# Ten hot tables instead of eight in a DLRM tower, with a short first chunk and new engine orders

**Profile.** How to read it: one execution, slowest core, us unless ns; L and a number is a source line. 1 busy time by engine, 2 the same in 40 slices (tenths; PEclk the granted TensorE clock), 3 DMA queues, 4 the chain that set the end, 5 groups by cost and what they waited for, 6 DMA issues and landing times.

```text
span 126.0 us, 2429 instructions
## 1 busy us (share of the span) xinstructions
PE 107.4 (85%) x946; PEld 89.0 (71%) x946; DVE 77.8 (62%) x145; ACT 75.3 (60%) x125; POOL 78.1 (62%) x80
## 2 busy tenths in 40 slices
PE   5939999999999979819716999799999796996992
PEld 5727686887868858619606988488898584976971
DVE  5389429999599769290479757531418943068241
ACT  7999099995997891190496269506038943375010
POOL 3888788977888887888787878787878720000000
PEclk9997699999999999986995599999999999999999
DMA  2989999996676211211121212121212110000000
GB/s 55 264 249 246 255 247 241 245 228 178 176 198 226 55 44 42 61 48 47 47 62 42 62 47 62 42 60 44 66 43 62 42 47 0 5 0 0 0 0 1
DMA packets 7415, 12.10 MB, mean 96 GB/s; under 512 B 2742, under 2 KB 3510, under 8 KB 7405
## 3 DMA queue, kind: packets, MB, share of 16 engines
q1 hardware_dynamic: 5101, 7.23, 22.2%
q0 software_dynamic: 2304, 4.72, 14.5%
HBM read 11.95 MB, written 0.00 MB: 95 GB/s over the span
## 4 chain that ended last, share of the span: by engine, by line
PE 69%; DVE 14%; issue 8%; ACT 7%; POOL 0%; POOLq 0%; DVEq 0%
PE gram L388 16%; DVE dots L687 7%; PE gram L353 6%; PE gram L355 5%; PE layer L402 4%; PE layer L398 4%; PE layer L399 4%; PE turned L370 4%; PE layer L353 3%; PE h_turned L355 3%; PE layer L355 3%; PE h_turned L353 3%; ACT hot_hi L516 3%; PE h_turned L326 3%; ACT feat_even L544 2%
## 5 line engine op out<-in xcount | busy, mean ns | idle before, releaser
L318 POOL DMA_INDIRECT rows<-in_tbl,ids_all x72 | 77.2, 1072 | 22.8 <-issue 20.7
L687 DVE COPY dots<-gram 27x224 f32<-27x224 f32 (+1 forms) x32 | 11.7, 367 | 14.9 <-PE gram L388 14.6
L668 DVE TENSOR_SCALAR onehot<-hot_ids_all,row_no 125x1024 fp32r<-125x1024 f32 x30 | 20.5, 743 | 0.0
L559 ACT COPY dots<-gram 27x224 f32<-27x224 f32 (+1 forms) x32 | 10.8, 339 | 10.1 <-PE gram L388 9.8
L653 DVE TENSOR_TENSOR hot_lo<-hot_rows,hot_hi 125x1280 fp32r<-125x1280 f32 (+1 forms) x8 | 11.3, 1412 | 7.5 <-ACT hot_hi L516 7.5
L353 PE MATMUL gram<-onehot,hot_hi 125*128 125x512 f32 x28 | 11.9, 426 | 2.6 <-DVE onehot L668 2.5
L370 PE MATMUL turned<-ident,rows 128*128 128x128 f32 x72 | 11.1, 276 | 3.3 <-DVE hot_rows L678 3.3
L370 PEld LDWEIGHTS turned<-ident,rows 128*128 128x128 f32 x72 | 8.8, 140 | 5.6 <-issue 3.5
L388 PE MATMUL gram<-hot_rows 128*64 128x54 f32 x256 | 10.5, 258 | 2.2 <-DVE hot_rows L678 2.2
L388 PEld LDWEIGHTS gram<-hot_rows 128*64 128x64 f32 x256 | 10.2, 173 | 2.9 <-issue 2.9
L388 PE MATMUL gram<-feat_even 128*64 128x54 f32 x256 | 9.4, 241 | 3.0 <-issue 3.0
(11 more groups left out here) (119 smaller groups left out, 212.3 us busy)
## 6 DMA issues: line engine op xcount, KB each, us to landing
hot_rows<-in_tbl SPq DMA_DIRECT2D x12, 280.0 KB
rows<-in_tbl,ids_all POOLq DMA_INDIRECT x72, 2.5
hot_rows<-in_tbl SPq DMA_DIRECT2D x4, 224.0 KB
w_dense<-in_W_top SPq DMA_DIRECT2D x2, 256.0 KB, 5.4
w_mid<-in_W_top SPq DMA_DIRECT2D x1, 512.0 KB, 8.4
hot_rows<-in_tbl SPq DMA_DIRECT2D x12, 32.5 KB
dense_rows<-in_r_dense_features SPq DMA_DIRECT2D x1, 256.0 KB, 6.0
b_all<-in_b_top SPq DMA_DIRECT2D x1, 128.0 KB, 4.1
```

The lines of the kernel that those rows point to most:

```text
L318: pool.indirect_dma_start(rows[:, GROUP * j + i, :], None, tables[f], bass.IndirectOffsetOnAxis(ap=ids_all[:, t, f:f + 1], axis=0)).then_i ...
L559: last = nc.scalar.copy(dots_block(s, r), gram_block(s, r))
L668: nc.vector.tensor_scalar(onehot[0:HOT_P, n % ONES], hot_ids_all[:, 2 * p:2 * p + 2, :], row_no[:, LAYOUTS.index(BLOCKS[p]), col:col + 1], ...
L687: last = nc.vector.tensor_copy(dots_block(s, r), gram_block(s, r))
```

**Old kernel.**

| | us |
|---|---|
| median of 3 runs (lowest, highest) | 127.43 (127.33, 127.55) |
| time of the profiled execution | 128.09 |
| span of the profile | 126.0 |
| TensorE busy | 107.4 |
| VectorE busy | 77.8 |
| ScalarE busy | 75.3 |
| GpSimd busy | 78.1 |

**Task.**

```python
# ids [512, 26]; 26 tables of 1000 to 125000 rows of 128 floats; dense [512, 128]
e = jnp.stack([tbl_f[ids[:, f]] for f in range(26)], axis=1)
combined = jnp.concatenate([dense[:, None, :], e], axis=1)          # [512, 27, 128]
dots = jnp.einsum('bnd,bmd->bnm', combined, combined)[:, I, J]      # I, J = triu_indices(27, k=1)
h = jnp.concatenate([dense, dots, dense], axis=1)                   # [512, 607]
h = jnp.maximum(h @ W_top1 + b_top1, 0.0)                           # 512 wide
h = jnp.maximum(h @ W_top2 + b_top2, 0.0)                           # 256 wide
y = h @ W_top3
```

**Change tried.** Tables 17 and 18 become a fifth hot pair; 16 tables in four groups are left to gather. The first pair is loaded and used in chunks of 2, 3 and 3 blocks, the others in two chunks of 5; in a block the high passes of both tables come ahead of the low ones, and the first block waits for the low part only between them. For the first chunk VectorE makes the first one-hot ahead of the low part. All of the groups of tile 1 are turned in the hot phase. Behind it, the order on TensorE is dot(0), two turns, the dense part of the first layer of tile 0, dot(1), first layer 0, dot(2), first layers 1 and 2, dot(3); ScalarE and VectorE have orders to match, and more of the weights' split is done in the hot phase. The first layer of the last tile runs one half of its columns after the other, with the turn and the second layer of the first half inside the second.

```diff
-HOT_PAIRS = [(5, 10), (19, 20), (21, 22), (23, 24)]
-HOT_TABLES = [f for pair in HOT_PAIRS for f in pair]
+HOT_PAIRS = [(5, 10), (17, 18), (19, 20), (21, 22), (23, 24)]
+HOT_TABLES = sorted(f for pair in HOT_PAIRS for f in pair)
 HOT = len(HOT_TABLES)
 PAIRS = len(HOT_PAIRS)
 HOT_P = 125
-BLOCKS = [8, 10, 10, 10]
+BLOCKS = [8, 10, 10, 10, 10]
 LAYOUTS = sorted(set(BLOCKS))
 MAX_BLOCKS = max(BLOCKS)
-HALF_BLOCKS = MAX_BLOCKS // 2
-CHUNKS = 2 * PAIRS
+CHUNKS = [(0, 0, 2), (0, 2, 5), (0, 5, 8)] + [(p, a, a + 5) for p in range(1, PAIRS) for a in (0, 5)]
+CHUNK_BLOCKS = 5
+FIRST_CHUNK = [[q for q, c in enumerate(CHUNKS) if c[0] == p][0] for p in range(PAIRS)] + [len(CHUNKS)]
...
-MEMBERS = [[0, 1, 2, 3], [6, 7, 8, 9], [11, 12, 13, 14], [15, 16, 17, 18], [4, 25]]
+MEMBERS = [[0, 1, 2, 3], [6, 7, 8, 9], [11, 12, 13, 14], [15, 16, 4, 25]]
...
-DENSE_AFTER = 1
-TURN_AFTER = {2: [(0, 0)], 3: [(0, 1)], 4: [(0, 2)], 5: [(0, 3)], 6: [(0, 4)], 7: [(1, 0), (1, 1)]}
+DENSE_AFTER = 2
+
+SPREAD_AFTER = {1: 2, 3: 3, 5: 4}
+TURN_AFTER = {3: [(0, 0)], 4: [(0, 1)], 5: [(0, 2)], 6: [(0, 3)], 7: [(1, 0)], 8: [(1, 1)], 10: [(1, 2), (1, 3)]}
...
-TURNS_IN = [{1: (2, 0), 4: (2, 1)}, {0: (2, 2), 4: (2, 3), 6: (2, 4)}, {0: (3, 0), 2: (3, 1), 4: (3, 2), 6: (3, 3)}]
-W_FIRST = 3
-W_EARLY = 5
+TURNS_IN = [{0: (2, 2), 5: (2, 3)}, {0: (3, 0), 3: (3, 1)}, {0: (3, 2), 6: (3, 3)}]
+W_FIRST = 4
+W_EARLY = 2
+
+W_SPARE = 3
...
-        hot_sum = [[gram[:, 2, :], gram[:, 3, :]],
-                   [layer[:, :], h1_turned[:, :, :].rearrange("p k b -> p (k b)")]]
+        hot_sum = [[layer[:, :], h1_turned[:, :, :].rearrange("p k b -> p (k b)")],
+                   [gram[:, 2, :], gram[:, 3, :]]]
...
-        last_halves = [gram[:, 0, 0:H1 // 2], gram[:, 1, 0:H1 // 2]]
-        last_turned = [turned[:, 0, 0, :], turned[:, 1, 0, :], layer[:, 0:P], gram[:, 2, 0:P]]
+        last_halves = [turned[:, h, 0:H1 // 2 // P, :].rearrange("p i b -> p (i b)") for h in range(2)]
+        last_turned = [gram[:, 0, 0:P], gram[:, 1, 0:P], layer[:, 0:P], gram[:, 2, 0:P]]
...
             def hot(q):
-                p, blocks = q // 2, blocks_of(q)
-                if q % 2 == 0 and p >= 2:
+                p, a, b = CHUNKS[q]
+                if a == 0 and p >= 2:
                     pe.wait_ge(hotT_ready, p - 1)
                 pe.wait_ge(hi_ready, q + 1)
-                pe.wait_ge(lo_ready, q + 1)
-                for c in range(blocks):
-                    if c < blocks - 1:
+                for c in range(b - a):
+                    if c < b - a - 1:
                         n = vec_to(q, c)
                         ones = onehot[0:HOT_P, n % ONES]
                         pe.wait_ge(onehot_ready, n + 1)
                     else:
                         ones = onehot_act[q % 2]
                         pe.wait_ge(onehot_act_ready, q + 1)
-                    for h in range(2):
+                    pair = len(HOT_PAIRS[p])
+                    for h in range(pair):
                         nc.tensor.matmul(hot_sum[p % 2][h], hot_hi[q % 2][:, h, c, :], ones[:, h, :],
-                                         start=q % 2 == 0 and c == 0, stop=False)
+                                         start=a + c == 0, stop=False)
+                    if c == 0:
+                        pe.wait_ge(lo_ready, q + 1)
+                    for h in range(pair):
                         last = nc.tensor.matmul(hot_sum[p % 2][h], hot_lo[q % 2][:, h, c, :], ones[:, h, :], start=False,
-                                                stop=q % 2 == 1 and c == blocks - 1)
+                                                stop=a + c == BLOCKS[p] - 1)
                     last.then_inc(onehot_used, 1)
...
-                        turn_h1(t - 1)
+                        turn_h1(2 * t - 4)
...
-            def first_layer(t):
+            def first_layer(t, dense_done=False):
                 if t > 0:
                     pe.wait_ge(h1_ready, t)
-                first_layer_dense(t)
+                if not dense_done:
+                    first_layer_dense(t)
                 for k in range(STEPS):
                     if k in TURNS_IN[t]:
                         turn(*TURNS_IN[t][k])
                     last = first_layer_dots(t, k)
-                    if t == 1 and k == STEPS // 2:
-                        turn_h1(0)
+                    if t == 2 and k == STEPS // 2:
+                        turn_h1(1)
...
-            def last_layers():
+            def last_dense():
 
                 t, half = TILES - 1, H1 // 2
-                pe.wait_ge(dots_vec, TILES)
-                pe.wait_ge(dots_act, TILES)
                 for h, out in enumerate(last_halves):
                     first_layer_dense(t, out, slice(half * h, half * (h + 1)))
-                for k in range(STEPS):
-                    for h, out in enumerate(last_halves):
-                        last = first_layer_dots(t, k, out, slice(half * h, half * (h + 1)))
-                        if k == STEPS - 1:
-                            last.then_inc(last_half_done, 1)
-                nc.tensor.matmul(last_layer2, ones_row[:, :], b2_all[0:1, :], start=True, stop=False)
-                for k in range(K2):
-                    if k % (K2 // 2) == 0:
-                        pe.wait_ge(last_half_ready, 1 + k // (K2 // 2))
+
+            def last_turn(h):
+
+                pe.wait_ge(last_half_ready, 1 + h)
+                for k in range(K2 // 2 * h, K2 // 2 * (h + 1)):
                     nc.tensor.transpose(last_turned[k], h1[:, P * k:P * (k + 1)], ident[:, :]).then_inc(
                         (last_turned_act, last_turned_vec)[k % 2], 1)
-                for k in range(K2):
+
+            def last_second(h):
+                for k in range(K2 // 2 * h, K2 // 2 * (h + 1)):
                     pe.wait_ge((last_h1T_act, last_h1T_vec)[k % 2], 1 + k // 2)
                     last = nc.tensor.matmul(last_layer2, h1T[:, k, :], w_mid[:, k, :], start=False, stop=k == K2 - 1)
-                last.then_inc(last_sum_done, 1)
+                return last
+
+            def last_layers():
+
+                t, half = TILES - 1, H1 // 2
+                for h, out in enumerate(last_halves):
+                    for k in range(STEPS):
+                        last = first_layer_dots(t, k, out, slice(half * h, half * (h + 1)))
+                        if h == 0 and k == STEPS - 1:
+                            nc.tensor.matmul(last_layer2, ones_row[:, :], b2_all[0:1, :], start=True, stop=False)
+                        if h == 1 and k == 2:
+                            last_turn(0)
+                        if h == 1 and k == 5:
+                            last_second(0)
+                    last.then_inc(last_half_done, 1)
+                last_turn(1)
+                last_second(1).then_inc(last_sum_done, 1)
...
             dot(0)
-            turn(1, 2)
-            turn(1, 3)
-            turn(1, 4)
-            dot(1)
+            turn(2, 0)
+            turn(2, 1)
             pe.wait_ge(hotT_ready, PAIRS)
             pe.wait_ge(dense_lo_ready, 1)
             pe.wait_ge(dsum_lo_ready, 1)
+            first_layer_dense(0)
+            dot(1)
             pe.wait_ge(w_lo_ready, STEPS)
-            first_layer(0)
+            first_layer(0, dense_done=True)
             pe.wait_ge(wmid_loaded, 16)
             pe.wait_ge(ones_made, 1)
             pe.wait_ge(small_loaded, 16 * 3)
+            dot(2)
             first_layer(1)
             second_layer(0)
-            dot(2)
+            first_layer(2)
             second_layer(1)
-            first_layer(2)
-            turn(3, 4)
             dot(3)
+            last_dense()
             second_layer(2)
             last_layers()
...
+            act.wait_ge(wsum_ready, 1)
+            nc.scalar.copy(w_dsum_hi[:, :], w_dense[:, 0, :]).then_inc(dsum_hi_ready, 1)
+            act.wait_ge(lo_ready, len(CHUNKS))
             feats(1, 1)
             act.wait_ge(hotT_ready, PAIRS - 1)
             feats_hot(0, 0, HOT - 2)
-            act.wait_ge(onehot_used, used_to(CHUNKS))
-            for h in range(2):
-                f = HOT_PAIRS[-1][h]
-                last = nc.scalar.copy(featT[0][:, :, 1 + f], hot_sum[(PAIRS - 1) % 2][h][:, 0:P])
-            last.then_inc(tile_hot, 1)
+            act.wait_ge(onehot_used, used_to(len(CHUNKS)))
+            for t in range(2):
+                for h, f in enumerate(HOT_PAIRS[-1]):
+                    last = nc.scalar.copy(featT[t][:, :, 1 + f], hot_sum[(PAIRS - 1) % 2][h][:, P * t:P * (t + 1)])
+                if t == 1:
+                    last = feats_hot(1, 0, VEC_HOT[0])
+                last.then_inc(tile_hot, 1)
+            feats(1, 3)
             hot_out(PAIRS - 1)
             act.wait_ge(dots_zeroed, 1)
             spread(0)
-            act.wait_ge(hotT_ready, PAIRS)
-            feats_hot(1, 0, VEC_HOT[0])
-            feats_hot(1, VEC_HOT[1], HOT).then_inc(tile_hot, 1)
-            feats(1, 3)
```

(155 more changed lines are left out.)

72 lines of the change are left out of this document (34 added, 38 removed).

**Predicted.** TensorE was taken to bound the kernel up to about 52 us; 8 us later in the hot phase and 12.9 earlier behind it, less a little for a new wait, gave 123.2 us, 8 times in 10 between 120.0 and 127.0.

**Effect.** New time over old: 1.048, so slower.

The changed kernel takes 133.32 us (median of 10 runs, 132.13 to 134.89) against 127.38 us for the kernel before in the same comparison: a ratio of 1.048, 95% interval 1.043 to 1.054. It is slower by about 6 us, and outside the range that was given. Runs of one kernel spread by a few per cent (the kernel before took 124.9 to 130.7 us over all comparisons), so a difference of one or two microseconds against it is not clear of that spread. The span of the profile of the changed kernel is 131.0 us, the one before was 126.0.

A forecast was written before the change was run, and what follows sets the result against it.

The forecast's parts named there:

- an earlier start: Start of the hot phase: with two blocks, high passes and one-hot first, the first product begins about 2.5 us earlier.
- end of the hot phase: Last hot product: ends near 60 instead of 52.2 us, 8 us later.
- gap between the hot phase and dot(0): Before dot(0): a late turn emptied by ScalarE comes earlier, so 3.9 us become 1.5, a gain of 2.4.
- dot(0) and dot(1) at a better clock: In dot(0) and dot(1), 5.22 and 6.38 us: fewer idle gaps give back half of 3.5 us.
- gap between dot(0) and dot(1): Between these dots, 5.85 us: eight spreads need 3.1, turns and first-layer dense passes fall into them, gain 2.5.
- last tile by halves: At the end, after dot(3): running the last tile by halves gives 0.8 us.
- The pair's price: Hot phase on TensorE: the fifth pair's passes, one more spread and two groups of turning cost about 10.5 us.
- Shorter gaps and a better clock up to dot(1): From the last hot product through dot(1): shorter gaps and a fuller clock win 6.65 us.
- Hidden spreads between dot(1) and dot(3): Between dot(1) and dot(3): spreads hidden by dots ahead of a first layer, dense passes moved, no fifth group; 5.5 us won.
- a new wait of dot(2) on ScalarE: Before dot(2), behind the hot phase: a new wait on ScalarE takes a little off the gain.
- The gathers taken away: Before dot(3): no gather of a fifth group holds it up, gain about 1.5 us.
- The other side: Hot phase: ScalarE and VectorE stretch the eleven chunks and the clock falls behind it, giving 129 us; chance of slower 0.14.

**Why the prediction was wrong.**

It forecast 123.2 us: 8 us more in the hot phase, in which the tables read whole are picked by one-hot products (10.5 for the fifth pair, less 2.5 for an earlier start) and 12.9 us less behind it. The kernel takes 133.3 us instead of 127.4. **The main cause of the loss: the fifth hot pair costs about 10 us on TensorE, which is the engine that bounds the hot phase, and the gathers it replaces were hardly waited for.** The pair put alone into the kernel before took 137.5 us against 127.6.

That price was forecast, nearly in its size. **What failed is what was to pay for it.** Behind the hot phase dot(t) forms all products of the features of tile t, spreads copy them out of PSUM, and turn (t, g) transposes gathered group g of tile t. The spreads that were to be hidden between dot(1) and dot(3), with what else was to shorten that stage, should have won 5.5 us; the stage became 1.1 us longer, because a turn at the head of the first layer waits 4.9 us for VectorE. The earlier start should have won 2.5 us, and the first product came no earlier. So the new orders win only some 4 of the 10 us back (137.5 to 133.3). With that turn and the next one moved to later steps of the layer the kernel took 129.2 us, which is 1.6 us above the median of the kernel before and within the spread of its runs: even then nothing is won.

In the profiles, in us (negative is won):

| step | predicted | measured |
|---|---|---|
| end of the hot phase: pair +10.5, start −2.5 | +8.0 | +12.1 |
| gap between the hot phase and dot(0) | −2.4 | −3.0 |
| dot(0) and dot(1) at a better clock | −1.75 | −3.8 |
| gap between dot(0) and dot(1) | −2.5 | −2.5 |
| end of dot(1) to start of dot(3): dense passes, hidden spreads, no fifth group | −5.5 | +1.1 |
| dot(3) to the end: last tile by halves | −0.8 | +1.1 |
| sum of the spans | −4.95 | +5.0 |

- *The pair's price.* Right in kind, nearly right in size. 10.5 us was forecast; a pair takes 10.7 us from its start to that of the next, without the pair's work the hot phase ended 9.1 us earlier, and the pair alone in the kernel before moved the end of the hot phase by 11.75 us, of which the first product accounts for 0.9 (it started at 10.48 us there, at 9.62 before).
- *An earlier start, worth 2.5 us.* Wrong by 4 to 5 us. The first product starts at 9.60 us, when TensorE is through with its warm-up turns, though its operands were ready by 8.5 us. In the chain of the kernel before it started at the same time:

```profile
9.62 0.47 PE gram L353
```

  The step also forgot the engine behind the first product. A chunk costs ScalarE a one-hot of 2.2 us (1.15 and 1.06) whether it has two blocks or five, and a copy of ids of 1.0 us came between. ScalarE's timeline in the changed kernel:

```profile
7.64 1.15 ACT L552 ACTIVATE distance<-hot_ids_all,row_no_neg 125x1024 f32<-125x1024 f32 x1 [1.90 <-DVE hot_ids_all L674]
8.82 1.06 ACT L555 ACTIVATE onehot_act<-distance 125x1024 fp32r<-125x1024 f32 x1
9.78 0.99 ACT L533 COPY hot_ids_all<-turned 125x1024 f32<-125x1024 f32 x1
10.68 0.83 ACT L542 CAST hot_hi<-hot_rows 125x768 fp32r<-125x768 f32 x1
```

  The last line is the high part of the second chunk, at 10.68 us; VectorE's low part and one-hot follow it, and TensorE, done with the first chunk at 11.8 us, waited 1.5 us for that one-hot. The first pair was done at 19.8 us, 0.2 later than before, and the next one began at 21.5 us instead of 20.6. So of the 12.1 us by which the hot phase ends later, 1.4 are not the pair's, at 10.7 us a pair; with four pairs and five groups as before, and the new start, it ended at 54.98 us, 2.8 later than in the kernel before: where 2.5 us were to be won, the new start and order cost 1.4 to 2.8. With the first pair in two chunks of four the next pair began 2.4 us earlier, and the time of the whole was the same, 133.4 us.
- *Shorter gaps and a better clock up to dot(1).* Right, and larger than forecast, 9.3 us instead of 6.65. dot(0) begins 0.9 us after the last hot product, because ScalarE has copied out the first of tile 1's groups that are its own before the hot phase ends (at 60.2 us). The granted clock reads full up to dot(1), and dot(0) and dot(1) take 3.9 us each instead of 5.2 and 6.4.
- *Hidden spreads between dot(1) and dot(3), worth 5.5 us.* This is the step that failed most: 6.6 us off. The forecast laid the copying out of dot(1) under the first layer of tile 0, but that layer now begins with turn (2, 2). Its bank comes free only when VectorE has copied tile 2's first group, and VectorE does so after the low part of tile 0's products and after all of its copying out of dot(1). TensorE waited 4.9 us, and then its granted clock was 0.5 (1.2 GHz) from 82 to 84 us, with passes of 0.43 us instead of 0.23. With turns (2, 2) and (2, 3) at steps 5 and 6 of that layer this stage took 30.45 us instead of 34.1, and the kernel 129.16 us. The forecast named a new wait of dot(2) on ScalarE and took it as small; the one that came was on VectorE and sat ahead of the layer. Even so only 2.6 of the 5.5 us are there (the stage took 33.0 us in the kernel before): the later turns still wait 1.2 and 0.5 us, and dot(2) 0.75 us for ScalarE.
- *The last tile by halves, worth 0.8 us.* Wrong by 1.9 us. The turn of the first half (0.22 us), its second layer (0.86) and the bias (0.62) now stand between the passes of the second half, 1.7 us in all; the tail behind the last pass is only 0.8 us shorter, since the copy of the second half (0.43 us) no longer runs beside the bias. This is read from the two traces; it was not tried alone.
- *The gathers taken away.* Forecast as 1.5 us of the stage before dot(3). The pair alone in the old orders left 72.4 us behind the hot phase instead of 73.8: at most 1.4 us for eight gathers of 1.3 us each, and half of that is dot(0) and dot(1) at a better clock. The gathers ran beside TensorE's work, and the pair moved their job to the engine that was full.
- *The other side.* 129 us was named for the case that the chunks stretch and the clock still falls. The chunks did not stretch much (10.7 us a pair instead of 10.5, with the turns of tile 1 among them) and the clock held until 81 us; the time was lost by price and by order.

Two checks bound the pair's price in the new orders. With its hot work left out (two features zero) the kernel took 127.2 us, 6.1 less; with turns (2, 2) and (2, 3) moved as well 122.0, 7.1 less than with the moved turns and the pair. That is less than 10, in part because a shorter hot phase shows waits for gathers that the long one hides: 2.3 and 3.2 us for one turn. And with the two tables gathered again, in orders otherwise like the new ones, it took 131.7 us (130.5 to 133.2): the gap of 3.9 us before dot(0) and one of 6.0 between dot(0) and dot(1) came back, since only two of tile 1's five groups were turned ahead of dot(0). So in the orders that were tried gain and price are tied: turning all of tile 1 early went with four groups, and four groups cost a hot pair. Whether another order with five groups beats both isn't settled.

**What to carry to other kernels.**

Work that is moved from a busy but unwaited engine onto the one that bounds the stage costs its full time there; look first at whether anything waits for the engine that it frees (here eight gathers gave back at most 1.4 us for 10). Where an engine takes its instructions in the written order, as TensorE did here, a small instruction at the head of a stage inherits the whole queue of the engine that frees its buffer, so for each moved instruction write down what its engine's partner still has to do before it. And price a finer first chunk by the engine with a fixed cost per chunk, not by the first product.

**What the runs showed that was not expected.**

TensorE's pace at the start differs between profiles in which the granted clock reads 1.00 from 3 to 10 us. Twelve warm-up turns and the first hot product behind them, in TensorE's timeline of the changed kernel:

```profile
7.12 2.82 PE L335 MATMUL h_turned<-ident 128*128 128x128 f32 x12
9.60 0.59 PE L361 MATMUL layer<-onehot,hot_hi 125*128 125x512 f32 x1
```

and in that of the kernel with the pair's hot work left out:

```profile
6.21 1.53 PE L336 MATMUL h_turned<-ident 128*128 128x128 f32 x12
8.26 0.70 PE L362 MATMUL gram<-onehot,hot_hi 125*128 125x512 f32 x2 [0.52 <-DVE onehot L695]
```

They take 2.82 us against 1.53, and the first hot product at 9.60 us against 8.26, though its operands were ready by 8.5 us in the first too. The Trainium skill, "TensorE: Matmul & The Clock Gate", section "Seeing it yourself", says that the clock events in traces have been seen to be unreliable; these lines agree, for the clock reads full in both while the pace differs. A second sign: with the pair alone in the kernel before, the hot passes from 11 to 14 us start 0.43 us apart, as they do at a granted clock of 0.5, while the granted clock reads 1.00. The first pair ended at 19.8 and 19.3 us all the same: the second chunk's one-hot was waited for 1.5 us in the first and 2.2 us in the second.

A gap does not always bring the clock down: the wait of 4.9 us did (0.57 from 81 to 85 us), that of 1.7 us before dot(1) did not, and with the later turns, which split the long wait into 1.2, 0.5 and 0.75 us, it read 0.998 over the whole span. Nor does the length of a gap alone decide here: with the two tables gathered again dot(0) ran at a full clock (4.2 us) behind a gap of 3.9 us, and in the kernel before, behind the same gap, it took 5.2 us, with the clock at 0.64 from 56 to 60 us.
